# Many rows of zeros in place of one behind three gathered tables, and a node product moved ahead of a Gram product

## What was changed

Three of the four tables get 896 more rows, stored as zeros early on, and a node at (partition p, column t) that is no destination looks up row `EPAD + 7p + t mod 7` instead of the one last row. In layer 0's loop (n == 0) the next node product is issued before the Gram product.

```diff
-ZERO_ROW = EPAD - 1
+ZEROS = 7 * P
...
-        table = [dram("sums0", (EPAD, CW))] + [dram(f"sums{n}", (EPAD, D)) for n in (1, 2, 3)]
+        table = [dram("sums0", (EPAD + ZEROS, CW))] + [dram(f"sums{n}", (EPAD + ZEROS, D)) for n in (1, 2)] + [dram("sums3", (EPAD, D))]
...
+        absent = WK[:, 10, 2 * P:2 * P + NT].bitcast(i32)
...
-            sp.wait_ge(zgroup, 64)
+            for n in range(3):
+                width = CW if n == 0 else D
+                sp.dma_start(table[n][EPAD:EPAD + ZEROS, :].rearrange("(p k) c -> p k c", p=P), XM[:, :, 0:width]).then_inc(zgroup, 16)
+            sp.wait_ge(zgroup, 112)
...
+            pool.iota(absent.rearrange("p (a c) -> p a c", c=7), [[0, NT // 7], [1, 7]], base=EPAD, channel_multiplier=7).then_inc(consts, 1)
...
                     if n == 0:
-                        p1_gram(q + (n + 1) * EG, u)
                         if more:
                             next_rows(q, i, u)
+                        p1_gram(q + (n + 1) * EG, u)
...
-            link(ts(cum, posn, -1.0, float(ZERO_ROW), ALU.mult, ALU.add))
+            link(dve.tensor_copy(cum, absent))
+            link(tt(cum, cum, posn, ALU.subtract))
             link(tt(cum, cum, MASK[:, :], ALU.mult))
```

More of the change, by code:

```diff
@@ L387, in table_view @@
             def table_view(n, q, width):
-                return table[n].rearrange("(t p) w -> p t w", p=P)[:, span(q), 0:width]
+                return table[n][0:EPAD, :].rearrange("(t p) w -> p t w", p=P)[:, span(q), 0:width]
             def agg_store(n, q, i, u, width):
@@ L401, in boundary @@
                     sp.wait_ge(bd_sc, 16 * n)
-                t = table[n].rearrange("(t p) w -> t p w", p=P)
+                t = table[n][0:EPAD, :].rearrange("(t p) w -> t p w", p=P)
                 sp.dma_start(FR[0:ET, 0:width], t[:, 0, :]).then_inc(bd_l, 16)
@@ L708, in _ @@
             mm(pY[0:1, 0:D], bconv[:, 0:1], wk_a[:, D:2 * D], start=True, stop=True).then_inc(comp_mm.sem, 1)
-            pe.wait_ge(consts, 4)
+            pe.wait_ge(consts, 5)
             keys_f.passed(pe)
@@ L1471, in _ @@
             dve.tensor_copy(kt[:, 0:3, :], kti[:, 0:3, :]).then_inc(keys_f.sem, 1)
-            dve.wait_ge(consts, 4)
+            dve.wait_ge(consts, 5)
             dve.tensor_copy(iota_h, iota_i)
```

## The program it belongs to

```python
agg = segment_sum(h[src], dst, n)            # edges are sorted by dst
...
x = _layernorm(x + _L0_gnn_ref(...)); x = _layernorm(x + _L1_gnn_ref(...))
x = _layernorm(x + _L2_gnn_ref(...)); x = _layernorm(x + _L3_gnn_ref(...))

src = jax.random.randint(key, (12500,), 0, 50000)
dst = minimum((50000 * uniform(key, (12500,)) ** 2.0).astype(int32), 49999); sorted
```

## The kernel as it stood

| what | before |
|---|---|
| median of 3 runs | 1902.74 us (1901.32 to 1902.84) |
| the profiled execution, timed | 1910.05 us |
| its span | 1908.3 us |
| PE / DVE / ACT / POOL busy | 68% / 61% / 56% / 44% |
| gathers from the tables (`GS<-sums,IX`) | x294, 287.2 us of POOL |
| traffic | 244.20 MB, mean 128 GB/s |

### Profiler output for the unedited kernel

How to read it: one execution, slowest core, us unless ns; L and a number is a source line. 1 busy time by engine, 2 the same in 40 slices (tenths; PEclk the granted TensorE clock), 3 DMA queues, 4 the chain that set the end, 5 groups by cost and what they waited for, 6 DMA issues and landing times. The chain is left out here.

```text
span 1908.3 us, 33216 instructions
## 1 busy us (share of the span) xinstructions
PE 1304.7 (68%) x7732; PEld 1045.7 (55%) x7732; DVE 1164.8 (61%) x4362; ACT 1069.4 (56%) x4475; POOL 839.0 (44%) x856
## 2 busy tenths in 40 slices
PE   3775556877477636676666747567999899997420
PEld 1343445776367534454555635446878688886420
DVE  5764656655467747876788832225557677776750
ACT  0431544766377825544667622227867677777970
POOL 4673674000655335553665245540123233332775
PEclk9987766988677968887789777888999899998565
DMA  3112454444689747764465578882269555554221
GB/s 87 43 48 57 141 145 116 140 142 128 68 143 154 143 103 122 147 120 110 127 175 166 155 130 157 142 132 68 77 214 309 157 153 154 154 153 133 87 81 38
DMA packets 265274, 244.20 MB, mean 128 GB/s; under 512 B 21129, under 2 KB 228118, under 8 KB 265226
## 3 DMA queue, kind: packets, MB, share of 16 engines
q1 hardware_dynamic: 243146, 205.85, 35.3%
q0 software_dynamic: 22080, 37.82, 18.0%
HBM read 145.88 MB, written 98.98 MB: 128 GB/s over the span
## 5 line engine op out<-in xcount | busy, mean ns | idle before, releaser
L595 POOL DMA_INDIRECT GS<-sums,IX x294 | 287.2, 977 | 117.4 <-issue 85.8
L595 POOL DMA_INDIRECT GS<-in_x,IX x196 | 200.4, 1023 | 75.9 <-issue 53.1
L663 POOL TENSOR_TENSOR GS<-WK,pn 128x896 f32<-128x896 f32 x56 | 113.7, 2030 | 235.3 <-ACT pn L1377 235.3
L1049 ACT ACTIVATE WK<-WK 128x128 f32<-128x128 f32 x490 | 144.0, 295 | 51.6 <-issue 24.8
L1049 ACT ACTIVATE WK<-pX 128x128 f32<-128x128 f32 x350 | 91.1, 290 | 72.9 <-PE pX L759 52.1
L759 PEld LDWEIGHTS pX<-wM,WK 128*128 128x128 f32 x700 | 112.5, 251 | 25.3 <-issue 25.3
L688 POOL DMA_INDIRECT out<-YS,OUTI x98 | 103.8, 1059 | 50.3 <-issue 28.6
L759 PE MATMUL pX<-wM,WK 128*128 128x128 f32 x700 | 124.2, 347 | 0.0
L595 POOL DMA_INDIRECT GS<-lookup_dram,IX x98 | 94.6, 965 | 39.5 <-issue 28.4
L625 POOL DMA_INDIRECT sums<-LR,REPI x4 | 4.0, 1007 | 245.2 <-issue 163.8
L765 PE MATMUL acc<-XM 128*128 128x129 f32 x392 | 63.7, 327 | 62.8 <-DVE XM L1603 62.5
(11 more groups left out here) (365 smaller groups left out, 4113.9 us busy)
## 6 DMA issues: line engine op xcount, KB each, us to landing
WK<-x_dram SPq DMA_DIRECT2D x60, 448.0 KB, 4.0
WK<-in_xT SPq DMA_DIRECT2D x58, 448.0 KB, 5.5
out<-GS SPq DMA_DIRECT2D x56, 448.0 KB, 3.2
sums<-PT SPq DMA_DIRECT2D x42, 448.0 KB, 3.0
x_dram<-XM SPq DMA_DIRECT2D x32, 448.0 KB, 4.8
x_dram<-WK SPq DMA_DIRECT2D x28, 448.0 KB
WK<-sums SPq DMA_DIRECT2D x28, 448.0 KB, 11.4
sums<-PT SPq DMA_DIRECT2D x14, 462.0 KB, 4.0
```

The costliest lines, as they stand in the source:

```text
L595: pool.indirect_dma_start(GS[:, u, k, 0:width], None, rows_of, bass.IndirectOffsetOnAxis(ap=IX[:, u, k:k + 1], axis=0)).then_inc(gathered[ ...
L663: pool.tensor_tensor(GS[:, u, :, 0:D], scratch(10 + u), pn[:, u, 4, :].unsqueeze(2).broadcast_to([P, G, D]), ALU.mult)\
L1049: last = A(junk[:, k, 0:D], src_t[:, k, :], ACT.Square, accum_out=ss[:, k:k + 1])
```

## Forecast, written ahead of the run

DMA was taken to bound the last table loop, its engines busy 88% of the time. The terms, 30 + 17 + 5 + 11 - 1 = 62 us off 1902.7, gave about 1841 us; predicted 1842 us, range 1808 to 1882.

## On the chip

Change in run time: -3.1%.

The kernel takes 1840.39 us (median of 4 runs, 1839.66 to 1843.56) against 1902.03 us before (1896.69 to 1902.84): a ratio of 0.9685, 95% interval 0.9664 to 0.9706. The profiled execution has a span of 1837.9 us, 70.4 less than before's.

A forecast was written before the change was run, and what follows sets the result against it.

The forecast's parts named there:

- Main cause: one row of zeros that four of five gathered rows were: In gathers from a table, most packets read one repeated 512-byte row, which makes them slow; 896 rows end that.
- The estimate of 14 us of DMA per MB against 4: Gathers from a table cost some 14 us of DMA per MB, gathers of rows of x 4.
- Last table loop, 30 us: Last table loop: a group falls from 12.3 us to about 10.1, limited by GpSimd's gather issues; 30 us back.
- Layer 1, 17 us: Sums of layer 1: of VectorE's 43.5 us of waits, 16.8 is start-up; 17 us return.
- Layer 2, 5 us: Layer-2 loop: it waits mostly for VectorE, so only 5 us come back.
- Layer 0's loop, 11 us: Layer 0's loop: the next node product starts 2 us earlier, shortening TensorE's wait for copied sums; 11 us.
- I count 0.8 us in each of 14 groups: Layer 0's loop: gain per group from the earlier node product and shorter wait for copied sums, 11 us in all.
- The other side: Table traffic, not repetition, slows packets; moved Gram product delays layer 0's sums 1 us a group: 1915 us; slower 0.03.
- The costs, 1 us: Added stores of zeros hide behind the histogram; the added copy and iota cost about 1 us.

## Afterwards

### Why the prediction was right, and where its terms were off

The forecast was 1842 us (1808 to 1882), and 1840.39 was measured. Its main mechanism held, but that the total came so near is in part luck: the terms were 30 us in the last table loop, 17 in layer 1, 5 in layer 2, 11 in layer 0's loop and 1 lost, which is 52 for the gathers and 11 for the order of products. In medians the 896 rows alone, with the old order kept, brought 40.5 us (1900.88 to 1860.39), and the order 20.0 (1860.39 to 1840.39). The gathers were priced too high and the order too low, by about the same.

**Main cause: one row of zeros that four of five gathered rows were.** It was predicted that the gathers from a table were slow because most of them read the same row. It held. Of 12,500 sources 9,967 are nobody's destination. With the spread undone alone (all of them to one new row) the kernel took 1877.15 us in place of 1840.39: 36.8 of the 61.6 us gained. The software queue's packets in the last table loop took a mean of 481 ns in place of 120, and those of 4,096 bytes, which carry eight rows each, 953 in place of 232. The row was another one than before, so the old row's place or history can explain no more than the 4.8 us that are left beside this and the 20.0 us of the order, less than these medians can tell apart. Two rows in place of one brought 1843.93 us, seven 1841.47. The estimate of 14 us of DMA per MB against 4 was near: the trace's packet records of the last table loop give 97.7 us for 6.43 MB before (15.2) and 23.9 us for 6.48 MB after (3.7).

**Last table loop, 30 us: right.** 28.4 us came back (157.2 to 128.8). Its DMA share fell from 0.88 to 0.59, and it now runs at the pace of GpSimd's issues, 9.68 us a group, as was said (9.7, with 10.1 for the whole group). VectorE's wait of 128.9 us for the gathers could give back only what lay above that pace; it still waits 95.8 us there.

**Layer 1, 17 us: right within 4.** 13.6 us came back (213.4 to 199.8), and VectorE's wait for gathers fell as much, 43.5 to 29.6 us.

**Layer 2, 5 us: wrong.** It took 211.2 us after and 208.7 before, although its DMA share fell from 0.64 to 0.40. Taking over a third of the DMA share away moved nothing: the gathers were not what ended last. GpSimd waited 72.3 us there after, 71.0 before, for VectorE to free the buffers; and of the 22.2 us that VectorE waited for gathers before, 16.2 were one wait at the start, which left 6.0 for faster packets to touch. In all kernels with the old order it took 208.6 or 208.7 us, in those with the new one 209.3 to 212.2; whether the new order adds to it is not settled. In the stretch behind it, from the destination loop's first transposes to the first scaling of the last table loop, 5.0 us came back that the sum didn't have; why stays open, and part of it may be that the profiled execution of before was a long one.

**Layer 0's loop, 11 us: mis-sized, 25.2 us were measured** (168.5 to 143.3). The step that failed is "I count 0.8 us in each of 14 groups": it priced the earlier start of the node product and the shorter wait for the copied sums, and took the clock as given. That chain was right: at full clock a group takes 8.35 us with the new order and a mean of 9.19 with the old, and with the old order and the pause filled with matmuls of zeros 10.5 us of the stretch remained (153.8 against 143.3). The other 14.6 us (168.4 to 153.8) are TensorE's clock, a term that the sum didn't have. With the old order TensorE paused 1.9 to 2.2 us in nearly every group ahead of its product of the sums with `w`, the granted clock of the loop was 0.89, and in the parts at 1.2 GHz that product took 2.6 to 3.3 us for 1.80. With the pause cut to 1.18 us by the new order, or filled by eight matmuls of zeros so that 0.5 to 0.9 us were left of it, the granted clock was 0.99 and 1.00. The added work made the whole kernel 10.1 us faster than the same order without it (1850.25 against 1860.39). The Trainium skill, "TensorE: Matmul & The Clock Gate", section "A second HAM failure mode: psum-queue depth-cycling", tells of a kernel in which short, frequent idle times of TensorE between groups of matmuls make the clock go back and forth between its two levels; this case's traces agree, 0.89 with pauses of 1.9 to 2.2 us in nearly every group and 1.00 with these filled.

**The other side.** The rival (slow packets by the table's traffic and not by the repetition, and layer 0 slower by a Gram product moved back) fell in both halves. One row, two rows or seven make the same traffic, with packets of 481, 130 and 116 ns. Undoing the order alone gave 1860.39 us, 20.0 slower than the whole change and not faster.

**The costs, 1 us:** not seen. From the start to the last lookup gather the kernel after took 313.2 us, the others with the added stores 311.7 to 316.3, and before 315.2; the stores of zeros were hidden.

### What to carry to other kernels

If most rows of a gather are one and the same "null" row, as here, give that row a few copies (seven neighbouring ones did all of it here, two nearly all) and let the index choose among them. Before a faster DMA is counted as gain, look stage by stage whether the gathers end last there; the same relief gave 28.4 us in one loop and none in another. And where TensorE pauses once per group and the loop's granted clock is below 1, price a reordering that shortens the pause with two terms: the microseconds of the chain (10.5 here) and what the loop would gain at full clock (14.6 here).

### What the runs showed of the hardware

- With four of five gathered rows one and the same 512-byte row of HBM, the packets of 4,096 bytes that carry the rows took a mean of 953 to 988 ns in the last table loop, against 232 with the reads spread (481 to 499 and 120 with the 4-byte packets counted in), and the plain transfers landed later, 11.6 against 5.8 us for a load of stored sums. That loop moved 145 GB/s at a share of 0.88 before and 177 at 0.59 after. The Trainium skill, "DMA: Bandwidth & Descriptors", section "Latency and other measured facts", gives HBM's access latency as 0.2 us on average and 2 us at high load; the 0.23 and 0.99 us here lie between the two, but the slower packets go with the lower rate of bytes.
- Before, a group of the last table loop took 12.0 us (157.2 us, less one scaling, over 13 groups) and read the one row about 712 times (9,967 over 14 groups): 17 ns a read, an estimate that holds if that row set the pace. GpSimd's 9.68 us a group ask for one every 13.6 ns. Two neighbouring rows were already enough in that loop (130 ns, 127.3 us), so rows 512 bytes apart do not share the limit there. Which part of the memory path holds it, no run here shows.
- Eight added matmuls per group, 1.49 us of TensorE each time, made a loop of 14 groups 14.6 us shorter in the profiled executions, with the granted clock up from 0.89 to 1.00 and no chain shortened. The whole kernel's median fell by 10.1 us.
